# Downsampling's even samples by transposes, a scaled eviction and a GpSimd addition; attention's probabilities right behind the scores

## The chip, the cores and the metric

The kernel runs on one core of a Trainium2 chip. Its engines are named as the profile names them: PE (TensorE), with PEld for its weight loads, DVE (VectorE), ACT (ScalarE), POOL (GpSimd) and SP (which issues DMAs). Each works through its own list of instructions, and they meet at semaphores. The metric is the device time of one execution in microseconds. TensorE's clock has two levels, 2.4 and 1.2 GHz, which the profile shows as a granted clock of 1.00 and 0.50.

## What is computed

The input is eight images of 112 by 112 positions with 48 channels. Two blocks act on each image. In the first, window attention (7 by 7 windows, 3 heads of 32) with a channel gate is added, and then a quantized feed-forward layer. In the second, a "convolution" is added, which this change touches, and then another feed-forward layer:

```python
x = x + attention(ln(x));  x = x + ffn_A(ln(x))
xu = upsample(ln(x))                    # rfft2 of a zero-stuffed 224 x 224 image
h  = xu @ W1.T + b1;  h = c0 + c1 * h + c2 * h * h;  h = h @ W2.T + b2
x  = x + lowpass(h)[::2, ::2]           # rfft2 with the edge frequency at one half
x  = x + ffn_B(ln(x))
```

Both resamplings are separable, so each is a product with a fixed matrix along one axis and then along the other. Along one axis the low-pass at the kept positions equals half of the even sample plus a dense 112 by 112 matrix (`dnT`) times the odd samples.

## The kernel before

Every engine has one hand-written list, and the order in it is the order of the code. The images run as a pipeline: while image i is in the fine-grid stage, image i+1 has its feed-forward layer A and image i-1 its layer B interleaved into it. For each of the middle images all engines go through four stages:

- `attention`: 16 strips of 7 rows. PE's `attend` issues for a strip `scores` (line 1482), `tokens` of the next strip (seven transposes, 1447), `probs` of the strip before (twelve transposes, 1495), `queries_keys` of the next strip (1454, 1459), `outputs` of the strip before (1508), `project` of the one before that (1517) and `values` of the next (1470). DVE does for the strip the bias (830), the maximum (837), its subtraction (839), the pooling (861), the sum (843), the reciprocal (845) and the normalized probabilities (847). ACT evicts the products and does the exponential (1213). POOL prepares the next strips' normalized inputs (741, 746), which PE's `tokens` reads and whose buffer it frees.
- `fine`: the loop over 56 slices of the fine grid, which fills `zdn`, the low-passed grid along the first axis, in the arena: the even samples in `zdn[:, 0:H]`, the odd ones in `zdn[:, H:2H]`.
- `down`: the second axis, in NG = 12 groups of CG = 4 channels. PE transposes the odd samples of a group (`down_t`, 1712, into bank 0 or 2), ACT evicts them to `zT`, and PE multiplies `dnT` with `zT` (1720) and adds half of the even samples by four products with `half_s`, half of the identity (1722), all into bank 4 or 5 (`down_f`). DVE adds the bank to the input `xi` and writes `xr` (1138, semaphore `ta["x"]`). All is doubled: a group waits for the one two before it. PE's order is `down_t(k+1)`, then `down_f(k)`. DVE does the last pieces of layers A and B ahead of the first addition (`tail_1`) and behind the fourth and the seventh (`tail_2`, `tail_3`). POOL has no part.
- `turn`: PE's first product of the next upsampling (1767), evicted by ACT and DVE, with the statistics of a later image between.

An f32 product stands in the trace as two instructions of PE, a transpose as one. The SP queue reloads `xi` when `ta["x"]` has counted the last group.

Of the kernel before, what the change touches and what calls it, by code (L numbers as in the profile page):

```python
# [16 lines left out]
ALU = mybir.AluOpType  # L17
# [13 lines left out]
def build(nc, ins, out):  # L31
# [21 lines left out]
    with ctx:  # L53
        def sb(name, shape, dt=F32):
            return ctx.enter_context(nc.sbuf_tensor(name, shape, dt))
# [37 lines left out]
        junk = sb("junk", [1, 1])  # L93
        upT = sb("upT_s", [H, H2])
        dnT = sb("dnT_s", [W, W])
        half_s = sb("half_s", [W, W])
# [120 lines left out]
        ta = phase("ta", "t zt f x")  # L217
# [16 lines left out]
        def _(sp):  # L234
# [16 lines left out]
            for g in range(LT):  # L251
                load(0, g)
            loads = [(ident[:, :], ins["ident"]), (ones[:, :], ins["ones"]),
                     (upT[:, :], ins["upT"]), (dnT[:, :], ins["dnT"]), (half_s[:, :], ins["half"]), (wqkv[:, :], ins["wqkv"]),
                     (wout[:, :], ins["wout"]), (bout[:, :], ins["bout"].partition_broadcast(H)),
                     (boutc[:, :], ins["boutc"]), (bias[:, :, :], ins["mask"]), (gw[:, :, :], ins["gw"]), (gb[:, :], ins["gb"]),
                     (c_w1[:, :, :], ins["cW1"]), (c_w1n[:, :, :], ins["cW1n"]), (c_w2[:, :, :], ins["cW2"]),
# [41 lines left out]
        NLD = 16 * (17 + 8)  # L299


        def cols(t, n):
# [403 lines left out]
        def _(g):  # L706
# [68 lines left out]
            def stats(i):  # L775
                for t in range(LT):
                    la_center(g, i, t)

            stats(0)
            attention(0)  # L780
            stats(1)
            attention(1)
            fine(0, 1, None)
            stats(2)
            with g.Fori(1, B - 2) as i:
                attention(i + 1)
                fine(i, i + 1, i - 1)
                stats(i + 2)
            attention(B - 1)
            fine(B - 2, B - 1, B - 3)  # L790
            fine(B - 1, None, B - 2)
            g.wait_ge(ta["x"], B * NG + 1)
            g.sem_inc(s_apart, 1)
            ffn()
# [3 lines left out]
        def _(v):  # L798
# [332 lines left out]

            def down(i, j, b):
                tail_1(j, b)
                if b is not None:
                    v.wait_ge(fb["x"], b * FT + FT + 1)
                for k in range(NG):
                    v.wait_ge(ta["f"], i * NG + k + 2)
                    nc.vector.tensor_tensor(xr[:, :, k * CG:(k + 1) * CG].rearrange("p a b -> p b a"),
                                            xi[:, bass.ds((i & 1) * W, W), k * CG:(k + 1) * CG].rearrange("p a b -> p b a"),
                                            ps[0:H, 4 + k % 2, 0:CG * W].rearrange("p (b a) -> p b a", b=CG), ALU.add)\  # L1140
                        .then_inc(ta["x"], 1)
                    if k == 3:
                        tail_2(j)
                    if k == 6:
                        tail_3(j)
# [28 lines left out]
        def _(a):  # L1174
# [56 lines left out]

            def attend(n, t, par, first=False, last=False):

                if not last:
                    tokens(n + 1)
                if not first:
                    probs(n - 1)
                exps(n)
                if not last:
                    queries(n + 1)  # L1240
                    keys(n + 1)
                if not first:
                    outputs(n - 1, t - 1)
                if not last:
                    values(n + 1, 1 - par)
# [150 lines left out]
            def down(i, j):  # L1396
                for k in range(NG):
                    a.wait_ge(ta["t"], i * NG + k + 2)
                    if k > 1:
                        a.wait_ge(ta["f"], i * NG + k)  # L1400
                    copy(zT[:, k % 2, :], ps[0:H, 2 * (k % 2), 0:CG * W]).then_inc(ta["zt"], 1)
                    if j is not None and k == 1:
                        job_square(a, j * ROUNDS + FT + 1, (2, 3))
                    if j is not None and k == 5:
                        job_std(a, j * ROUNDS + FT + 1, (2, 3))
# [31 lines left out]
        def _(p):  # L1437
# [82 lines left out]
            def attend(n, par, first=False, second=False, third=False, last=False):  # L1520

                scores(n)
                if not last:
                    tokens(n + 1)
                if not first:
                    probs(n - 1, early=second or third)
                if not last:
                    queries_keys(n + 1)
                if not first:
                    outputs(n - 1, 1 - par)  # L1530
                if not first and not second:
                    project(n - 2)
                if not last:
                    values(n + 1)
# [171 lines left out]
                body(i, j, b, NBODY - 1, nxt=False)  # L1706

            def down_t(i, k):
                if k > 1:
                    p.wait_ge(ta["zt"], i * NG + k)  # L1710
                for c in range(CG):
                    x = nc.tensor.transpose(ps[0:H, 2 * (k % 2), c * W:(c + 1) * W], zdn[:, H:2 * H, k * CG + c],
                                            ident[0:W, 0:W])
                x.then_inc(ta["t"], 1)

            def down_f(i, k):
                p.wait_ge(ta["zt"], i * NG + k + 2)
                if k > 1:
                    p.wait_ge(ta["x"], i * NG + k)
                mm(ps[0:H, 4 + k % 2, 0:CG * W], dnT[:, :], zT[:, k % 2, :], start=True, stop=False)  # L1720
                for c in range(CG):
                    x = mm(ps[0:H, 4 + k % 2, c * W:(c + 1) * W], zdn[:, 0:H, k * CG + c], half_s[:, :],  # L1722
                           start=False, stop=(c == CG - 1))
                x.then_inc(ta["f"], 1)

            p.wait_ge(s_ld, NLD)
            p.wait_ge(s_cw, 3)
# [118 lines left out]
def layouts(a):  # L1846
# [3 lines left out]
    f32 = np.float32  # L1850
    up, down = filters(W)
    d = {"x": x, "ident": np.eye(128, dtype=f32), "ones": np.full((H, 1), 1.0 / (H * W), f32),
         "upT": np.concatenate([up[0::2], up[1::2]]).T, "dnT": down[:, 1::2].T, "half": 0.5 * np.eye(W, dtype=f32),
         "mask": window_masks(H // WS), "wqkv": two_halves(a["L0_conv_w_qkv"]), "boutc": a["L0_conv_b_out"][:, None], "pos": a["L0_conv_pos_emb"],
         "wout": a["L0_conv_w_out"], "bout": a["L0_conv_b_out"]}
    d["gw"] = np.stack([a[f"L0_conv_mlp{k}_w{j}"] for k in (1, 2) for j in (1, 2)], 1)
# [47 lines left out]
```

## Time and profile before

| | |
|---|---|
| median of three runs (lowest, highest) | 5008.59 us (5007.98, 5015.29) |
| the profiled execution | 5013.64 us |
| its span, first to last instruction | 5011.8 us |
| PE busy, mean granted clock | 4486.3 us (90%), 0.917 |
| DVE, ACT, POOL busy | 3569.7 us (71%), 3187.7 us (64%), 613.9 us (12%) |

The busy share is an average over the four stages, which have different limits, so each stage has to be read by itself: the timeline of one group or one strip, the busy time of each engine in that stretch, and the waits. "issue" in a wait is time in which the engine waited for nothing that the profile shows.

### The profile page before, as it was taken

Reading aid. Unit: us, or ns where it says so; the run is one execution under the profiler, and the core shown is the slowest. Engines: PE = TensorE matmul, PEld = TensorE weight load, DVE = VectorE, ACT = ScalarE, POOL = GpSimd, SP = SyncE. Lnnn points to the kernel's source line nnn. Section 1 sums busy time; section 2 is a strip of 40 time slices with the busy share of each in tenths; the row PEclk is TensorE's granted clock in tenths of the full one; section 3 lists DMA queues with packets and bytes.
Section 4 is the critical chain, followed back from the end, with each engine's and each line's share of the span. In section 5 each row is a group of like instructions: output and inputs, shape, how many; then the busy total and the mean of one; then the engine's idle time right before and its main releaser. Section 6 shows DMA issues by size and latency. Waiting matters only on the chain.

```text
span 5011.8 us, 146116 instructions
## 1 busy us (share of the span) xinstructions
PE 4486.3 (90%) x51384; PEld 2841.0 (57%) x51384; DVE 3569.7 (71%) x6691; ACT 3187.7 (64%) x5870; POOL 613.9 (12%) x928
## 2 busy tenths in 40 slices
PE   3836899898998999988999889998899899999997
PEld 2715655675556745476555765566555675556554
DVE  4777766686776867767776777768677686774555
ACT  3635667576774767756775567756677476774764
POOL 4101100110001100011000200002000110100103
PEclk9856999988998989988999889998899898999996
DMA  2000000000000000000000000010000000000000
GB/s 55 1 0 2 0 0 0 20 1 4 7 7 24 1 5 7 7 23 1 6 7 7 21 1 7 7 25 2 2 7 7 24 1 5 7 7 4 8 7 22
DMA packets 29299, 43.62 MB, mean 9 GB/s; under 512 B 10760, under 2 KB 24904, under 8 KB 29064
## 3 DMA queue, kind: packets, MB, share of 16 engines
q1 hardware_dynamic: 24752, 40.37, 3.2%
q8 instruction: 158, 2.59, 0.2%
q10 hardware_dynamic: 2744, 0.01, 0.0%
q14 instruction: 77, 0.63, 0.0%
q0 software_dynamic: 1568, 0.03, 0.0%
HBM read 21.10 MB, written 19.27 MB: 8 GB/s over the span
## 4 chain that ended last, share of the span: by engine, by line
PE 68%; DVE 17%; issue 8%; ACT 3%; DVEq 1%; POOL 1%; ACTq 1%; DMA 1%; POOLq 0%; SPq 0%
PE ps L1575 9%; PE ps L1577 9%; PE ps L1566 7%; PE ps L1586 7%; PE ps L1589 6%; PE ps L1605 4%; PE ps L1598 3%; PE ps L1482 3%; DVE scratch L839 3%; DVE mx L837 3%; PE ps L1722 3%; DVE scratch L830 3%; PE ps L1470 2%; PE ps L665 2%; PE ps L1720 2%
## 5 line engine op out<-in xcount | busy, mean ns | idle before, releaser
L927 DVE COPY us<-ps 128x448 f32<-128x448 f32 x448 | 279.9, 625 | 477.0 <-PE ps L1566 465.0
L1176 ACT ACTIVATE gs<-ps 128x448 f32<-128x448 f32 x448 | 244.0, 545 | 581.8 <-PE ps L1589 575.4
L1268 ACT ACTIVATE hs<-ps 128x448 f32<-128x448 f32 x896 | 440.2, 548 | 85.7 <-PE ps L1575 81.1
L1575 PE MATMUL ps<-us,c_w 49*128 49x448 f32 x1792 | 471.7, 604 | 9.1 <-DVE us L927 8.2
L1566 PE MATMUL ps<-upT_s,ysl 112*128 112x224 f32 x1792 | 443.1, 371 | 30.9 <-POOL ysl L752 28.5
L1577 PE MATMUL ps<-us,c_w 128*128 128x448 f32 x896 | 470.0, 607 | 0.0
L1176 ACT ACTIVATE scratch<-ps 128x512 f32<-128x512 f32 (+3 forms) x512 | 399.7, 808 | 68.9 <-PE ps L1495 56.0
L1586 PE MATMUL ps<-hs,c_w2q 128*64 128x448 f32 x1792 | 441.1, 571 | 0.0
L752 POOL COPY ysl<-arena 112x192 f32 (+1 forms) x448 | 156.2, 349 | 2266.2 <-PE ps L1566 2188.6
L1589 PE MATMUL ps<-he,c_w2q 128*64 128x448 f32 x1792 | 417.6, 545 | 0.0
L1566 PEld LDWEIGHTS ps<-upT_s,ysl 112*128 112x128 f32 x1792 | 333.9, 196 | 114.6 <-issue 82.8
L636 ACT ACTIVATE scratch<-ps 128x448 f16<-128x448 f32 x630 | 321.3, 541 | 32.7 <-PE ps L665 20.9
L1577 PEld LDWEIGHTS ps<-us,c_w 128*128 128x128 f32 x896 | 136.4, 192 | 301.9 <-issue 301.9
L1605 PEld LDWEIGHTS ps<-gT,dnT_s 112*112 112x112 f32 x896 | 121.4, 174 | 317.2 <-DVE gT L939 296.1
L1598 PE MATMUL ps<-ident_s,gs 128*112 128x128 f32 x1792 | 270.4, 273 | 7.0 <-ACT scratch L636 7.0
L1176 ACT ACTIVATE xT<-ps 48x392 f32<-48x392 f32 x256 | 134.4, 525 | 210.6 <-PE ps L1447 209.1
L939 DVE COPY gT<-ps 112x384 f32<-112x384 f32 x448 | 245.7, 548 | 29.8 <-PE ps L1598 29.8
L1176 ACT ACTIVATE he<-us 49x448 f32<-49x448 f32 x448 | 257.6, 575 | 13.4 <-DVE us L927 2.6
L1605 PE MATMUL ps<-gT,dnT_s 112*112 112x192 f32 x896 | 259.5, 372 | 5.2 <-DVE gT L939 5.2
L843 DVE TENSOR_REDUCE ls<-pr 128x24 f32<-128x1176 f32 x128 | 176.4, 1378 | 120.7 <-ACT pr L1213 120.7
L1271 ACT ACTIVATE he<-ps 64x448 f32<-64x448 f32 x448 | 242.1, 540 | 19.9 <-PE ps L1577 9.1
L1495 PE MATMUL ps<-ident_s,pr 128*128 128x128 f32 x1536 | 225.5, 305 | 29.4 <-DVE pr L847 29.3
(177 smaller groups left out, 9487.0 us busy)
## 6 DMA issues: line engine op xcount, KB each, us to landing
out<-ostage SPq DMA_DIRECT2D x91, 144.0 KB
xi<-in_x SPq DMA_DIRECT2D x24, 504.0 KB
xi<-in_x SPq DMA_DIRECT2D x8, 450.0 KB
out<-ostage SPq DMA_DIRECT2D x91, 19.5 KB
xi<-in_x SPq DMA_DIRECT2D x24, 68.2 KB
out<-xb SPq DMA_DIRECT2D x3, 504.0 KB
out<-ostage SPq DMA_DIRECT2D x91, 4.5 KB
arena<-in_pos ACTq DMA_DIRECT2D x49, 0.2 KB
```

What stands on the lines that cost most here:

```text
L636: nc.scalar.activation(S["h16"][:, k, :], ps[:, banks[1][k], 0:PAIRS * H], ACT.Copy).then_inc(L["h16"], 1)
L927: nc.vector.tensor_copy(us[:, :], ps[:, 0, 0:PW]).then_inc(ma["us"], 1)
L939: nc.vector.tensor_copy(gT[:, :].rearrange("p (r c) -> p r c", c=C), ps[0:W, 5, :].rearrange("p (r c) -> p r c", c=PAD)[:, :, 0:C]).then_i ...
L1176: return nc.scalar.activation(dst, src, ACT.Copy)
L1268: nc.scalar.activation(hs[:, par, k // 2, :], ps[:, 1 + k, 0:PW], ACT.Square)\
L1566: i = mm(ps[:, 0, x * W2:(x + 1) * W2], ysl[:, 2 * x:2 * x + 2, :].rearrange("p a b -> p (a b)"), upT[:, :], start=True, stop=True)
L1575: mm(ps[:, 1 + 2 * s, 0:PW], c_w1[rows, 2 * s, :], us[rows, :], start=True, stop=True)\
L1577: mm(ps[:, 2, 0:PW], c_w1[:, 1, :], us[:, :], start=True, stop=True).then_inc(ma["b"], 1)
L1586: mm(ps[PAD * s:PAD * s + PAD, 4, 0:PW], c_w2q[:, 0, :], hs[:, par, s, :], start=True, stop=False)
L1589: i = mm(ps[PAD * s:PAD * s + PAD, 4, 0:PW], c_w2q[:, 1 + s, :], he[:, par, s, :], start=False, stop=True)
L1598: i = nc.tensor.transpose(ps[0:W, 5, o:o + 128], gs[:, x * W2 + half * W:x * W2 + (half + 1) * W], ident[:, :])
L1605: mm(ps[0:W, 6, 0:RW], dnT[:, :], gT[:, RW:2 * RW], start=True, stop=True).then_inc(ma["d"], 1)
```

## The change

In `down` the four products with `half_s` go. PE transposes the even samples too (into bank 1 or 3), ACT evicts them with the factor 0.5 into a part of `hs` (a buffer of the fine stage that is free by then), POOL adds them to `xi` and writes `xr`, and DVE adds the bank to `xr` in place. The load of `half_s` goes as well. POOL's twelve additions stand behind its part of the fine stage and ahead of the statistics, and take over the wait for layer B's last addition, which reads the old `xr`. In `attention`, `probs` of the strip before moves right behind `scores` on PE and ahead of `tokens` on ACT, and `outputs` moves ahead of `queries_keys` on PE.

```diff
@@ gpsimd
+            def down(i, b):
+                if b is not None:
+                    g.wait_ge(fb["x"], b * FT + FT + 1)
+                for k in range(NG):
+                    g.wait_ge(ta["ze"], i * NG + k + 2)
+                    nc.gpsimd.tensor_tensor(xr[:, :, k * CG:(k + 1) * CG].rearrange("p a b -> p b a"),
+                                            xi[:, bass.ds((i & 1) * W, W), k * CG:(k + 1) * CG].rearrange("p a b -> p b a"),
+                                            hs[0:H, 0, k % 2, :].rearrange("p (b a) -> p b a", b=CG), ALU.add)\
+                        .then_inc(ta["xe"], 1)
...
                 fine(i, i + 1, i - 1)
+                down(i, i - 1)
                 stats(i + 2)
@@ vector, down
-                if b is not None:
-                    v.wait_ge(fb["x"], b * FT + FT + 1)
                 for k in range(NG):
+                    v.wait_ge(ta["xe"], i * NG + k + 2)
                     v.wait_ge(ta["f"], i * NG + k + 2)
...
-                                            xi[:, bass.ds((i & 1) * W, W), k * CG:(k + 1) * CG].rearrange("p a b -> p b a"),
+                                            xr[:, :, k * CG:(k + 1) * CG].rearrange("p a b -> p b a"),
@@ scalar, attend
+                if not first:
+                    probs(n - 1)
                 if not last:
                     tokens(n + 1)
-                if not first:
-                    probs(n - 1)
                 exps(n)
@@ scalar, down
                     copy(zT[:, k % 2, :], ps[0:H, 2 * (k % 2), 0:CG * W]).then_inc(ta["zt"], 1)
+                    a.wait_ge(ta["te"], i * NG + k + 2)
+                    if k > 1:
+                        a.wait_ge(ta["xe"], i * NG + k)
+                    nc.scalar.activation(hs[0:H, 0, k % 2, :], ps[0:H, 2 * (k % 2) + 1, 0:CG * W], ACT.Copy, scale=0.5)\
+                        .then_inc(ta["ze"], 1)
@@ tensor, attend
                 scores(n)
+                if not first:
+                    probs(n - 1, early=second or third)
                 if not last:
                     tokens(n + 1)
                 if not first:
-                    probs(n - 1, early=second or third)
+                    outputs(n - 1, 1 - par)
                 if not last:
                     queries_keys(n + 1)
-                if not first:
-                    outputs(n - 1, 1 - par)
@@ tensor, down_t and down_f
+                for o, done, free in ((1, "t", "zt"), (0, "te", "ze")):
+                    if k > 1:
+                        p.wait_ge(ta[free], i * NG + k)
+                    for c in range(CG):
+                        x = nc.tensor.transpose(ps[0:H, 2 * (k % 2) + 1 - o, c * W:(c + 1) * W],
+                                                zdn[:, o * H:(o + 1) * H, k * CG + c], ident[0:W, 0:W])
+                    x.then_inc(ta[done], 1)
...
-                mm(ps[0:H, 4 + k % 2, 0:CG * W], dnT[:, :], zT[:, k % 2, :], start=True, stop=False)
-                for c in range(CG):
-                    x = mm(ps[0:H, 4 + k % 2, c * W:(c + 1) * W], zdn[:, 0:H, k * CG + c], half_s[:, :],
-                           start=False, stop=(c == CG - 1))
-                x.then_inc(ta["f"], 1)
+                mm(ps[0:H, 4 + k % 2, 0:CG * W], dnT[:, :], zT[:, k % 2, :], start=True, stop=True).then_inc(ta["f"], 1)
@@ tensor, turn
+                    if k == 1:
+                        p.wait_ge(ta["ze"], i * NG + 1)
```

On PE, one strip of `attention`'s loop, before (a product counts once here):

```order
L1482 MATMUL ps<-scratch,qs 64x49 x48
L1443 REGISTER_ALU
L1447 MATMUL ps<-ident_s,xs 48x112 x7
L1495 MATMUL ps<-ident_s,pr 128x128 x12
L1454 MATMUL ps<-xT,wqkv_s 96x392 x2
L1459 MATMUL ps<-xT,wqkv_s 96x392 x2
L1508 MATMUL ps<-scratch 32x49 x48
L1517 MATMUL ps<-wout_s,scratch 112x48 x7
L1470 MATMUL ps<-wqkv_s,xT 64x96 x16
```

and now, where the line numbers have moved by 18:

```order
L1500 MATMUL ps<-scratch,qs 64x49 x48
L1513 MATMUL ps<-ident_s,pr 128x128 x12
L1461 REGISTER_ALU
L1465 MATMUL ps<-ident_s,xs 48x112 x7
L1526 MATMUL ps<-scratch 32x49 x48
L1472 MATMUL ps<-xT,wqkv_s 96x392 x2
L1477 MATMUL ps<-xT,wqkv_s 96x392 x2
L1535 MATMUL ps<-wout_s,scratch 112x48 x7
L1488 MATMUL ps<-wqkv_s,xT 64x96 x16
```

The twelve transposes of the probabilities (1495, now 1513) stand directly behind the scores, and the values of the next strip (1470, now 1488) still follow `project` (1517, now 1535), which now follows the queries and keys.

On PE, the start of `down`, behind the last product of the fine stage, before:

```order
L1605 MATMUL ps<-gT,dnT_s 112x192
L1712 MATMUL ps<-ident_s,arena 112x112 x8
L1720 MATMUL ps<-zT,dnT_s 112x448
L1722 MATMUL ps<-half_s,arena 112x112 x4
L1712 MATMUL ps<-ident_s,arena 112x112 x4
L1720 MATMUL ps<-zT,dnT_s 112x448
L1722 MATMUL ps<-half_s,arena 112x112 x4
```

and now, where 1731 is the transpose of odd and even samples and 1739 the product with `dnT`:

```order
L1623 MATMUL ps<-gT,dnT_s 112x192
L1731 MATMUL ps<-ident_s,arena 112x112 x16
L1739 MATMUL ps<-zT,dnT_s 112x448
L1731 MATMUL ps<-ident_s,arena 112x112 x8
L1739 MATMUL ps<-zT,dnT_s 112x448
```

A group has eight transposes and one product where it had four and five.

On ACT, the same place before, where 538 is a square for layer A and 555 its root:

```order
L642 ACTIVATE scratch<-ps 112x384
L1176 ACTIVATE zT<-ps 112x448 x2
L538 ACTIVATE scratch<-scratch 112x384
L1176 ACTIVATE zT<-ps 112x448 x4
L555 ACTIVATE st<-st 112x8
L1176 ACTIVATE zT<-ps 112x448 x6
L1176 ACTIVATE arena<-ps 112x4x224 x3
```

and now:

```order
L641 ACTIVATE scratch<-ps 112x384
L1189 ACTIVATE zT<-ps 112x448
L1418 ACTIVATE hs<-ps 112x448
L1189 ACTIVATE zT<-ps 112x448
L1418 ACTIVATE hs<-ps 112x448
L537 ACTIVATE scratch<-scratch 112x384
L1189 ACTIVATE zT<-ps 112x448
L1418 ACTIVATE hs<-ps 112x448
```

Each eviction to `zT` is followed by one to `hs`, and the square comes behind four evictions where it came behind two.

## Rows read from the trace of the kernel before

**Rows 1.** Windows, third `down` at full clock: engine busy in us (x instructions), PEclk, DMA

```profile
2135.20:2162.70 27.50, 27.50 (x148) 24.09 (x148) 12.55 (x18) 5.67 (x11) 0.00 (x0) 1.00 0.00 1
```

**Rows 2.** Timeline, one group of it: start us, length, engine line op xcount [idle <-releaser]

```profile
2145.13 0.55 PE L1712 MATMUL ps<-ident_s,arena 112*112 112x112 f32 x4
...
2145.51 0.92 PE L1720 MATMUL ps<-zT,dnT_s 112*112 112x448 f32 x2
...
2146.27 1.59 PE L1722 MATMUL ps<-half_s,arena 112*112 112x112 f32 x8
...
2147.70 0.56 PE L1712 MATMUL ps<-ident_s,arena 112*112 112x112 f32 x4
...
2148.01 0.98 DVE L1138 TENSOR_TENSOR xr<-xi,ps 112x448 f32<-112x448 f32 x1 [1.57 <-PE ps L1722]
```

**Rows 3.** Timeline, that `down`'s first transposes and the first products of `turn`

```profile
2130.12 1.74 PE L1712 MATMUL ps<-ident_s,arena 112*112 112x112 f32 x8 [0.76 <-ACT scratch L642]
...
2162.74 5.47 PE L1767 MATMUL ps<-upT_s,xb 112*112 112x224 f32 x27
```

**Rows 4.** Lines by form: xcount | busy us, mean ns of one | idle before

```profile
L1176 ACT ACTIVATE arena<-ps 112x896 f32<-112x896 f32 x48 | 80.8, 1682 | 70.1 <-PE ps L1767 70.1
...
L367 POOL TENSOR_TENSOR scratch<-xi,ln_m 112x1344 f32<-112x1344 f32 x32 | 78.2, 2444 | 680.6 <-DVE ln_m L356 637.6 <-DVE ln_s L362 43.1
```

**Rows 5.** Waits, whole span: us in total, times, longest us

```profile
DVE scratch L830 <- PE ps L1482: 59.9, 55, 7.9
...
PE ps L1470 <- ACT qs L1195: 42.1, 87, 1.9
```

**Rows 6.** Timeline, three strips of the third `attention`

```profile
1108.44 0.89 PE L1470 MATMUL ps<-wqkv_s,xT 48*64 48x96 f32 x32 [0.41 <-ACT qs L1195]
...
1109.37 1.39 DVE L847 TENSOR_TENSOR pr<-pr,rl 128x1176 f32<-128x1176 f32 x1
...
1109.55 1.24 PE L1482 MATMUL ps<-scratch,qs 32*64 32x49 f32 x96 [0.21 <-issue]
...
1110.78 0.83 PE L1447 MATMUL ps<-ident_s,xs 112*48 112x112 f32 x7
...
1111.45 1.48 PE L1495 MATMUL ps<-ident_s,pr 128*128 128x128 f32 x12
...
1112.82 1.51 ACT L1176 ACTIVATE scratch<-ps 128x1024 f32<-128x1024 f32 x2
...
1112.86 0.90 PE L1454 MATMUL ps<-xT,wqkv_s 48*96 48x392 f32 x4
...
1113.91 1.38 DVE L839 TENSOR_TENSOR scratch<-scratch,mx 128x1176 f32<-128x1176 f32 x1
...
1114.47 1.08 PE L1508 MATMUL ps<-scratch 49*32 49x49 f32 x96
...
1115.49 1.58 PE L1517 MATMUL ps<-wout_s,scratch 96*112 96x48 f32 x14
...
1117.39 1.53 PE L1470 MATMUL ps<-wqkv_s,xT 48*64 48x96 f32 x32 [0.33 <-ACT qs L1195]
...
1118.32 1.39 DVE L847 TENSOR_TENSOR pr<-pr,rl 128x1176 f32<-128x1176 f32 x1
...
1121.08 1.38 DVE L830 TENSOR_TENSOR scratch<-ps,bias_s 128x1176 f32<-128x1176 f32 x1 [0.96 <-PE ps L1482]
...
1122.06 2.57 PE L1495 MATMUL ps<-ident_s,pr 128*128 128x128 f32 x12
...
1123.74 0.75 POOL L741 TENSOR_TENSOR xa<-xi,ln_m 112x336 f32 x1 [0.49 <-POOL xs L746]
1123.91 1.82 DVE L839 TENSOR_TENSOR scratch<-scratch,mx 128x1176 f32<-128x1176 f32 x1
```

**Rows 7.** Windows, PE around those strips: busy us (x instructions), PEclk, DMA

```profile
1117.60:1124.20 6.60, 6.60 (x146) 0.50 0.00 0
1124.40:1154.80 30.40, 26.94 (x901) 1.00 0.00 1
```

More of the change, by code:

```diff
@@ L95, in build @@
         dnT = sb("dnT_s", [W, W])
-        half_s = sb("half_s", [W, W])
         wqkv = sb("wqkv_s", [128, 3 * INNER])
@@ L216, in build @@
         ma = phase("ma", "ysl a us uc b hs c gs t gt d z ul")
-        ta = phase("ta", "t zt f x")
+        ta = phase("ta", "t te zt ze xe f x")
         fz = phase("fz", "sum " + LN + "xf xq t xt h h16 hr hq y y16 yb x")
@@ L253, in _ @@
             loads = [(ident[:, :], ins["ident"]), (ones[:, :], ins["ones"]),
-                     (upT[:, :], ins["upT"]), (dnT[:, :], ins["dnT"]), (half_s[:, :], ins["half"]), (wqkv[:, :], ins["wqkv"]),
+                     (upT[:, :], ins["upT"]), (dnT[:, :], ins["dnT"]), (wqkv[:, :], ins["wqkv"]),
                      (wout[:, :], ins["wout"]), (bout[:, :], ins["bout"].partition_broadcast(H)),
@@ L298, in _ @@
                 sp.wait_ge(s_st[g], NX[g] + 1)
-        NLD = 16 * (17 + 8)
+        NLD = 16 * (16 + 8)
         def cols(t, n):
@@ L777, in stats @@
                     la_center(g, i, t)
+            def down(i, b):
[3 more added lines that the diff above has]
+                    g.wait_ge(ta["ze"], i * NG + k + 2)
+                    g.sem_inc(s_apart, 1)
+                    nc.gpsimd.tensor_tensor(xr[:, :, k * CG:(k + 1) * CG].rearrange("p a b -> p b a"),
+                                            xi[:, bass.ds((i & 1) * W, W), k * CG:(k + 1) * CG].rearrange("p a b -> p b a"),
+                                            hs[0:H, 0, k % 2, :].rearrange("p (b a) -> p b a", b=CG), ALU.add)\
+                        .then_inc(ta["xe"], 1)
             stats(0)
@@ L783, in _ @@
             fine(0, 1, None)
+            down(0, None)
             stats(2)
@@ L790, in _ @@
             fine(B - 2, B - 1, B - 3)
+            down(B - 2, B - 3)
             fine(B - 1, None, B - 2)
+            down(B - 1, B - 2)
             g.wait_ge(ta["x"], B * NG + 1)
@@ L1708, in down_t @@
             def down_t(i, k):
-                if k > 1:
-                    p.wait_ge(ta["zt"], i * NG + k)
-                for c in range(CG):
-                    x = nc.tensor.transpose(ps[0:H, 2 * (k % 2), c * W:(c + 1) * W], zdn[:, H:2 * H, k * CG + c],
-                                            ident[0:W, 0:W])
-                x.then_inc(ta["t"], 1)
+                for o, done, free in ((1, "t", "zt"), (0, "te", "ze")):
[5 more added lines that the diff above has]
+                    x.then_inc(ta[done], 1)
             def down_f(i, k):
@@ L1719, in down_f @@
                     p.wait_ge(ta["x"], i * NG + k)
-                mm(ps[0:H, 4 + k % 2, 0:CG * W], dnT[:, :], zT[:, k % 2, :], start=True, stop=False)
-                for c in range(CG):
-                    x = mm(ps[0:H, 4 + k % 2, c * W:(c + 1) * W], zdn[:, 0:H, k * CG + c], half_s[:, :],
-                           start=False, stop=(c == CG - 1))
-                x.then_inc(ta["f"], 1)
+                mm(ps[0:H, 4 + k % 2, 0:CG * W], dnT[:, :], zT[:, k % 2, :], start=True, stop=True).then_inc(ta["f"], 1)
             p.wait_ge(s_ld, NLD)
@@ L1852, in layouts @@
     d = {"x": x, "ident": np.eye(128, dtype=f32), "ones": np.full((H, 1), 1.0 / (H * W), f32),
-         "upT": np.concatenate([up[0::2], up[1::2]]).T, "dnT": down[:, 1::2].T, "half": 0.5 * np.eye(W, dtype=f32),
+         "upT": np.concatenate([up[0::2], up[1::2]]).T, "dnT": down[:, 1::2].T,
          "mask": window_masks(H // WS), "wqkv": two_halves(a["L0_conv_w_qkv"]), "boutc": a["L0_conv_b_out"][:, None], "pos": a["L0_conv_pos_emb"],
```

## The prediction

> **What bounds the kernel now.** I read the clock and busy shares by stage first, then one repetition of each stage, then the waits. In the 27.5 us of the third `down` that run at full clock PE has no gap: it is busy for all 27.50, while DVE has 12.55, ACT 5.67 and POOL nothing [rows 1]. One group shows what PE does [rows 2]: from the transposes of one group at 2145.13 to those of the next at 2147.70 are 2.57 us, of which the transposes have 2145.51 − 2145.13 = 0.38, the product with `dnT` 0.76 (to 2146.27) and the eight instructions with `half_s` 1.43 (to 2147.70). (The lengths printed there are longer, since ends of matmuls are modelled; I go by starts.) DVE waits 1.57 us of each group for those products. So `down` is bound by PE, its twelve groups run from 2130.12 to the first product of `turn` at 2162.74 [rows 3], and a group costs what PE's instructions cost.
>
> `attention` is different. A strip at full speed takes DVE 1118.32 − 1109.37 = 8.95 us from one normalization (L847) to the next, with DVE at work almost throughout [rows 6]: there the bound is DVE. What is lost stands in the waits: DVE waited 59.9 us in 55 stretches for `scores` [rows 5]. The timeline shows one of these [rows 6]: 0.96 us ahead of the bias (L830) at 1121.08, because PE's `values` began at 1117.39 and took 1.53 us where a strip before took 0.89. From 1117.60 to 1124.20 the granted clock was 0.50, and 1.00 again after 1124.40 [rows 7]. The stretch ahead of that fall held a whole `project` (1.58) and then a wait of PE for `qs` ahead of `values` (0.33 us) [rows 6]; there are 87 such waits with 42.1 us [rows 5].
>
> **The change, `down`.** PE loses 1.43 us of a group and gains four transposes, 0.38 [rows 2]: 2 × 0.38 + 0.76 = 1.52, with 0.01 us between pieces 1.54, a saving of 1.03. Walked through one stage: the first eight instructions ran at half clock in 1.74 us [rows 3], which holds eight transposes; by that, 16 cost about 3.3 us where the records overlap a little, the first product at half clock 2 × 0.76 = 1.52, and PE is at about 2134.9. Then come ten pairs of transposes (0.78) and eleven products (0.76), 16.2 us, to 2151.1 instead of 2162.74: 11.6 us less per stage. That holds while nobody else needs over 1.54 us for a group. DVE has one addition of 0.98 [rows 2] and its tails, covered since it now has 0.56 us spare in each of twelve groups and, behind the last one, the first products of `turn`. ACT has two evictions; eleven took at most 5.67 us [rows 1], so 1.1 us a group. The unknown is POOL, which gets an addition of 112x448 that POOL does nowhere in this form. From below: POOL's contiguous 112x336 took 0.75 [rows 6] and 112x1344 2.444 [rows 4], so 1.68 ns an element over a start of 0.19, which makes 0.94 for 448. From above: the order of axes is turned over here, and reads or writes with a step are dear elsewhere: the strided eviction of ACT took 1682 ns for 896 [rows 4], 1.88 ns an element, and DVE's turned addition 0.98 for 448, 2.18 an element [rows 2], where its straight ones took 1.38 or 1.39 for 1176 [rows 6], 1.18 an element. Contiguous POOL times 2.18/1.18 is 0.19 + 448 × 3.1 = 1.58; I take about 1.4, between them and nearer the top because both rows with steps are dear, and 1.9 as the upper end. By 1.4 POOL is under PE's 1.54 and the sum stands; at 1.9 a group would take 1.9.
>
> The Trainium skill's page "GPSIMD Engine Reference", section "7. Performance pitfalls for Q7 kernels", says that SBUF reads with a step over eight bytes cost about half as much again for each element; as an estimate that makes 0.19 + 448 × 1.68 × 1.5 ns = 1.32 us, and the sum would be the same. No row of this kernel shows it.
>
> POOL at work has a price for DVE. The subtraction L839, with both inputs in SBUF, took 1.82 us when a POOL operation was running as it started and 1.38 without one [rows 6]. DVE's group additions read PSUM and have only one input in SBUF, so I let them run free; but the pieces of the tails (one behind the fourth addition, four behind the seventh, of such operations) may each wait up to one POOL addition, so 0 to 5 × 1.4 = 7 us a stage. Part of it lies in DVE's spare time; I take 3. Net 11.6 − 3 = 8.6, in eight stages about **−68 us**.
>
> The rest of this part costs nothing: the eviction into `hs` has its buffer free (PE and ACT are the last to use it in the fine stage), the wait that `turn` gets is for the last eviction, behind the first of its products, which run on for 5.47 us [rows 3]; the load of `half_s` is one of many at the start. POOL's additions stand ahead of its statistics, so these start some 20 us later, but POOL had nothing to do in `down` [rows 1] and is busy for 12% of the span. Its wait for layer B's last addition is the one DVE had at the same place. SP's reload of `xi` still waits for the last `ta["x"]`.
>
> **The change, `attention`.** No work is added; the order changes. With `probs` ahead of `tokens` and `outputs` ahead of `queries_keys`, ACT's copies of them (two took 1.51 us together [rows 6]) come earlier and `qs` is ready later than before, but PE also asks for it later: from the normalization's end ACT's chain gives `qs` after about 6.5 us, and `project` ends at about 7.0. So the wait ahead of `values` goes, and the gap moves to the wait of `outputs` for the evicted probabilities, with `tokens` (0.67) between, so it no longer adds to a stretch that holds all of `project`. If the clock falls because of that pair, most falls go, and with them DVE's waits for late `scores`. Of the 59.9 us I take two thirds back, 40; the rest belongs to the first strips of each stage, whose clock is low from the stage before. Against this stands a longer loop of PE: by the starts of its pieces [rows 6], scores 1.23, `probs` 1.41, tokens 0.67, a wait of about 0.6 (the copies' 1.51 less tokens and some overlap), outputs 1.02, queries and keys 1.61, `project` 1.57 and values 0.89 make 9.00, against DVE's 8.95. PE then has no slack to catch up: I take 0.1 us a strip, 128 strips, 13 us. Net 40 − 13 = **−27 us**; bounds −60 (all waits go) and +13 (none goes).
>
> **Sum.** 5013.64 − 68 − 27 = 4918.6 on the profiled execution, which was 5.05 above the median of the three runs; on the median that is **4914**. A measurement of this kernel can tell about 0.2%, 10 us, from no change.
>
> **The rivals.**
> (a) *`attention` gives nothing.* PE's loop becomes the bound, or falls of the clock come from something else (a low clock at a stage's start is there already [rows 3]). For it: 9.00 against 8.95. Against: the wait stands right ahead of the fall. It gives 5008.6 − 68 + 0 to 13 = 4941 to 4954, say 4950.
> (b) *POOL becomes the bound of `down`.* With p us for one addition a stage takes 12p + 3 (the first transposes and an eviction at half clock) instead of some 21 us; at p = 2.2 it saves only 32.6 − 12 × 2.2 − 3 = 3.2, 26 in all, and the time is 5008.6 − 26 − 27 = 4956. At p = 2.45 `down` gives nothing, above it costs. For it: no POOL row has this form; against: twice the straight price would be needed. With (a) as well: 4995 to 5008, within 0.2% or just under.
> (c) *Slower: the clock falls in `down`.* A group is then mostly transposes. If these don't hold the clock up, PE runs it at half: a transposing pair 2 × 0.815 (eight in 1.74 at half clock, less the overlap) + 1.52 = 3.15 us against 2.57, 0.58 × 96 groups = +56, less 27 for `attention`: 5008.6 + 29 = 5037. It decides against the change in `down` from about two thirds of the groups at half speed, and against the whole from about four fifths. Against: in the stretch at 0.50 from 1117.60 to 1124.20 PE's last work was the twelve transposes L1495 (2.57 us at 1122.06), and the clock rose right behind them [rows 6, 7].
>
> The Trainium skill's page "TensorE: Matmul & The Clock Gate", section "Part 4: PE-mode transpose", says that the full clock does not engage for transposes, since they do not count as a busy PE in the same way; by that rule (c) is what happens, and its time is 5037. The trace disagrees so far: the clock went from 0.50 to 1.00 right behind 2.57 us of transposes at the end of that stretch [rows 6, 7].
>
> **How the numbers follow.** Chances: the forecast 0.58, with 4885 to 4945 as its own range (tails free, all waits of `attention` gone; or 7 us a stage lost to POOL and half the gain in `attention`); (a) 0.20; (b) alone 0.10; (a) and (b) together 0.03; (c) 0.05; better than all this, near 4875, 0.04. The likeliest is the forecast, 4914. The range 4870 to 4975 takes in the forecast, (a), (b) and the better case, and leaves out (c), (a) with (b) and the tails of the others, together under 2 in 10. Faster by over 0.2%: 0.58 + 0.20 + 0.10 + 0.04 = 0.92; within: 0.03; slower: 0.05.
>
> **What would show each step.** In `down`: group starts of PE 1.54 us apart with PEclk at 1.00 and `turn` some 21 us behind the first transpose; POOL's line of additions with a mean under 1.5 us and DVE's group additions released by PE, not by POOL. If they are 1.9 or 2.2 apart and PE or ACT waits for POOL, (b); if PEclk is 0.50 there, (c). DVE's tail operations lengthened while POOL runs show the price I put at 3 us. In `attention`: the waits of PE for `qs` ahead of `values` gone, those of DVE for `scores` down from 59.9 to about 20, and strips still 8.95 apart; if the strips are 9.05 or more or the 59.9 stays, (a). I am wrong about the clock's cause if the waits for `qs` go and the falls stay.

## The result and the profile after

The changed kernel takes 4919.83 us (median of four runs, 4918.68 to 4925.54), 0.9822 of the kernel before with a 95% interval of 0.9807 to 0.9838: about 92 us less. The forecast was 4914. Its profiled execution took 4919.85 us. The sum came out, but its two halves did not: from first transposes to `turn` (for the last image to the last addition) the eight stretches of `down` are 49.8 us shorter in all, where 68 were forecast, and the eight of `attention` (first to last scores) 41.5 us, where 27 were. What follows is about these two differences.

The page's busy times of the changed kernel:

```profile
PE 4347.8 (88%) x51000; PEld 2698.7 (55%) x51000; DVE 3640.5 (74%) x6691; ACT 3218.8 (65%) x5966; POOL 803.0 (16%) x1024
```

PE lost 138 us of busy time. DVE has exactly as many instructions as before and 71 us more busy time: some of them became longer, in `down` (32 us) and in `attention` (45 us; some others became a little shorter).

**`down`.** The timeline of the fourth one (start us, length, engine, line, operation, in brackets the idle time before and who ended it); 1731 are the transposes, 1739 the product, 784 POOL's and 1151 DVE's addition, 543 to 579 the tail of layer A (the small operations of DVE that finish its normalization), 1784 `turn`:

```profile
2697.55 0.94 PE L1731 MATMUL ps<-ident_s,arena 112*112 112x112 f32 x8
...
2698.33 0.92 PE L1739 MATMUL ps<-zT,dnT_s 112*112 112x448 f32 x2
...
2699.08 0.95 PE L1731 MATMUL ps<-ident_s,arena 112*112 112x112 f32 x8
...
2700.23 0.53 DVE L543 TENSOR_REDUCE st<-scratch 112x8 f32<-112x384 f32 x1
...
2700.93 1.37 DVE L547 SCALAR_TENSOR_TENSOR st<-st,epst 112x8 f32<-112x8 f32 x1 [0.17 <-DVE st L543]
...
2703.71 6.70 POOL L784 TENSOR_TENSOR xr<-xi,hs 112x448 f32<-112x448 f32 x5 [1.44 <-ACT hs L1418]
...
2705.99 0.18 DVE L559 RECIPROCAL st<-st 112x8 f32<-112x8 f32 x1
2706.20 0.24 DVE L561 SCALAR_TENSOR_TENSOR st<-st 112x8 f32<-112x8 f32 x1
...
2706.48 1.30 DVE L563 TENSOR_TENSOR st<-st 112x8 f32<-112x8 f32 x1
...
2707.82 1.29 DVE L565 SCALAR_TENSOR_TENSOR st<-st 112x8 f32<-112x8 f32 x1
...
2709.15 1.68 DVE L579 TENSOR_TENSOR xb<-scratch,st 112x384 f32<-112x384 f32 x1
2710.74 1.71 DVE L1151 TENSOR_TENSOR xr<-xr,ps 112x448 f32<-112x448 f32 x2
...
2711.78 1.80 PE L1739 MATMUL ps<-zT,dnT_s 112*112 112x448 f32 x2 [3.63 <-DVE xr L1151]
...
2713.38 1.70 PE L1731 MATMUL ps<-ident_s,arena 112*112 112x112 f32 x8
...
2717.86 2.40 PE L1784 MATMUL ps<-upT_s,xb 112*112 112x224 f32 x11
```

A group takes 2699.08 − 2697.55 = 1.53 us of PE, against 2.57 before [rows 2]. But three small operations of the tail (547, 563, 565), on eight elements a partition, take 1.3 to 1.4 us each: POOL's additions run one behind the other, 6.70 us for five, and each of these three ends within 0.05 us of the end of the addition that runs beside it; 579 ends 0.4 us behind one. DVE's addition for the eighth group comes 5.6 us behind the seventh, PE waits 3.63 us for a bank, and then it runs at half clock: a product and the transposes behind it 1.6 us apart where it was 0.75. The windows on either side (us, PE, PEld, DVE, ACT and POOL busy with counts, PEclk, DMA, GB/s):

```profile
2694.40:2700.60 6.20, 6.20 (x41) 4.56 (x40) 4.34 (x6) 4.32 (x9) 5.38 (x4) 1.00 0.01 3
...
2711.70:2717.80 6.10, 6.02 (x14) 3.40 (x15) 2.66 (x3) 1.09 (x2) 1.36 (x1) 0.50 0.00 0
```

In the first stretch eight transposes and one product alternate at a clock of 1.00. In all seven stretches that have a tail the clock falls 0.1 to 2.6 us behind the start of the eighth addition, and in the last one it does not fall. The groups of the lines (by form: count, busy us, mean ns of one, idle before):

```profile
L784 POOL TENSOR_TENSOR xr<-xi,hs 112x448 f32<-112x448 f32 x96 | 131.8, 1398 | 267.4 <-ACT hs L1418 264.5 <-issue 2.1
...
L1151 DVE TENSOR_TENSOR xr<-xr,ps 112x448 f32<-112x448 f32 x96 | 90.4, 957 | 53.3 <-PE ps L1739 42.1 <-POOL xr L784 11.2
...
L563 DVE TENSOR_TENSOR st<-st 112x8 f32<-112x8 f32 x34 | 13.6, 399 | 1.2
```

POOL's addition is 1.40 us. DVE's, which reads one input from PSUM, is not lengthened: 0.96, and 0.98 before [rows 2]. Of the 34 operations L563, seven stand in a `down` with a tail (the last image has none), and these took 1.29 or 1.30 us each; the other 27 took 0.17.

**`attention`.** One strip of the third, from normalization (861) to normalization; 1526 are `outputs`, 1535 `project`, 1488 `values`, 875 the pooling, 740 a POOL addition for the next strips; and then three rows of the waits (us in total, times, longest):

```profile
1105.39 1.38 DVE L861 TENSOR_TENSOR pr<-pr,rl 128x1176 f32<-128x1176 f32 x1
...
1109.62 1.08 PE L1526 MATMUL ps<-scratch 49*32 49x49 f32 x96 [0.58 <-ACT scratch L1189]
...
1110.51 1.41 POOL L740 TENSOR_TENSOR xa<-xi,ln_m 112x336 f32 x1 [0.49 <-POOL xs L745]
...
1111.23 1.05 DVE L875 TENSOR_TENSOR scratch<-scratch,xb 112x336 f32<-112x336 f32 x1
...
1112.12 1.58 PE L1535 MATMUL ps<-wout_s,scratch 96*112 96x48 f32 x14
...
1113.63 0.89 PE L1488 MATMUL ps<-wqkv_s,xT 48*64 48x96 f32 x32
...
1114.34 1.39 DVE L861 TENSOR_TENSOR pr<-pr,rl 128x1176 f32<-128x1176 f32 x1
```

```profile
PE ps L1526 <- ACT scratch L1189: 76.4, 117, 1.3
...
DVE scratch L844 <- PE ps L1500: 24.7, 13, 7.8
...
PE ps L1488 <- ACT qs L1208: 15.1, 16, 1.7
```

The wait of PE behind `project` is gone in the steady strip and stands ahead of `outputs` (0.58), DVE's wait for scores fell from 59.9 us in 55 to 24.7 in 13 [rows 5], and the strip still takes 8.95 us. Counted from the starts of DVE's subtraction, 92 of 120 strips take under 9 us (59 before), and the clock falls in none of them (25 falls before).

The pooling is what became longer here, 0.86 us in the mean where it was 0.50. It has two inputs in SBUF and now starts while POOL's addition 740 runs; that addition took 0.75 before [rows 6] and takes 1.41 here, where it starts beside DVE's subtraction. A strip does not become longer by it, because DVE's sum behind the pooling waits for the exponential: it starts 2.66 us behind the start of the subtraction, before (1113.91 to 1116.57) as now (1109.93 to 1112.59). DVE's waits for the exponential fell from 120.7 to 78.3 us.

### The profile page after: what moved, and what is told of

Same layout as the page of the kernel before. It is cut to its first block, busy times and chain, and to the rows that moved or that the text cites. A ratio compares the mean times of both kernels' runs of the same rounds, so it can differ in the third digit from the quotient of the medians.

```text
span 4918.0 us, 145877 instructions
## 1 busy us (share of the span) xinstructions
PE 4347.8 (88%) x51000; PEld 2698.7 (55%) x51000; DVE 3640.5 (74%) x6691; ACT 3218.8 (65%) x5966; POOL 803.0 (16%) x1024
## 4 chain that ended last, share of the span: by engine, by line
PE 59%; DVE 23%; issue 9%; ACT 5%; DVEq 1%; POOL 1%; ACTq 1%; DMA 1%; POOLq 0%; SPq 0%
PE ps L1593 9%; PE ps L1595 9%; PE ps L1584 7%; PE ps L1604 7%; PE ps L1607 6%; PE ps L1623 4%; PE ps L1616 3%; DVE scratch L853 3%; DVE mx L851 3%; DVE ls L857 3%; DVE scratch L844 3%; ACT pr L1226 3%; PE ps L664 2%; PE ps L678 2%; PE ps L682 2%
## 5 line engine op out<-in xcount | busy, mean ns | idle before, releaser
L1284 ACT ACTIVATE he<-ps 64x448 f32<-64x448 f32 x448 | 241.6, 539 | 19.9 <-PE ps L1595 9.2
L1286 ACT ACTIVATE he<-ps 64x448 f32<-64x448 f32 x448 | 240.9, 538 | 10.9
L1607 PEld LDWEIGHTS ps<-he,c_w2q 128*64 128x64 f32 x1792 | 129.8, 138 | 211.5 <-issue 188.5
```

Source lines behind the costliest of these rows:

```text
L1607: i = mm(ps[PAD * s:PAD * s + PAD, 4, 0:PW], c_w2q[:, 1 + s, :], he[:, par, s, :], start=False, stop=True)
```

## Experiments

**The halves apart.** One kernel has only the order of `attention`, the other only the new `down`.

> The reordering of `attention` alone, with `down` as before. My prediction had 27 us less (4985 or so). The trace of the changed kernel, read by stage, has the sixteen-strip stretches 41 us shorter in all: then 4970. If the stages only look shorter because the clock was carried over from a cooler or warmer stage in front, the two halves don't add up and this run is near 4985 or above.

Measured: 4969.76 us, 0.9925 of before (0.9904 to 0.9946), against 5010.48 on this chip: 41 us less. The strips are those of the changed kernel (mean 9.07 us, no fall).

> The new `down` alone, with `attention` in the order of before. My prediction had 68 us less (4944). The trace of the changed kernel has the eight stretches from the first transpose to `turn` 50 us shorter in all: then 4962. Theory: what is missing against 8 x 11.5 is the tail of layer A that DVE does between its additions, whose operations wait for POOL's running addition; the gap behind the seventh addition is then 5.6 us long here too.

Measured: 4944.25 us, 0.9865 (0.9840 to 0.9891): 66 us less in the median, as the prediction had it and not the 50 that the stretches gave. But its four runs lie between 4934 and 4964, and the profiled one is the slowest of them. In that one `down` is 46 us shorter than before, and the gap behind the seventh addition is 5.6 us as in the changed kernel. With the order of before in `attention` the time spreads (this run, and the kernel before on this chip, 5000 to 5028), with the new one it hardly does (4967 to 4974 for the order alone). The medians of the two halves add up to 107 us, where both together bring 92, so they can't be added to better than some 15 us; where the faster runs of the new `down` alone gain the rest no trace shows. That the order alone is worth 41 us stands; the worth of `down` I take from its stretches.

**POOL held back.** A wait is added to POOL, and nothing else changes:

```diff
@@ gpsimd, down
                 for k in range(NG):
+                    if j is not None and k == 8:
+                        g.wait_ge(jb["xn"], j * FT + FT + 1)
```

> The changed kernel with one more wait: POOL holds back its addition for the ninth group until DVE has finished the tail of layer A, which stays in one piece behind the seventh addition. Theory (the tail is slow because of POOL at work beside it): at most the first of its operations waits, the four later ones are back at 0.17 to 0.6 us, the gap behind the seventh addition is 1.8 to 3 us instead of 5.6, the clock holds, and the time is 4885 to 4900, although a wait was added. Rival (the tail is too much for DVE at that place): the added wait can only cost, 4920 to 4930.

Measured: 4880.83 us (4874.07 to 4883.65), 39 us below the changed kernel, by adding a wait. The timeline of the tail, at the place that it has in the changed kernel:

```profile
2105.65 0.20 DVE L559 RECIPROCAL st<-st 112x8 f32<-112x8 f32 x1
2105.89 0.23 DVE L561 SCALAR_TENSOR_TENSOR st<-st 112x8 f32<-112x8 f32 x1
...
2106.15 0.17 DVE L563 TENSOR_TENSOR st<-st 112x8 f32<-112x8 f32 x1
2106.35 0.17 DVE L565 SCALAR_TENSOR_TENSOR st<-st 112x8 f32<-112x8 f32 x1
...
2106.55 0.56 DVE L579 TENSOR_TENSOR xb<-scratch,st 112x384 f32<-112x384 f32 x1
...
2107.03 0.95 DVE L1153 TENSOR_TENSOR xr<-xr,ps 112x448 f32<-112x448 f32 x1
2107.44 5.35 POOL L786 TENSOR_TENSOR xr<-xi,hs 112x448 f32<-112x448 f32 x4 [1.35 <-DVE xb L579]
```

0.17, 0.17 and 0.56 where they were 1.30, 1.29 and 1.68: the work was never too much for DVE. The next addition follows 2.24 us behind the seventh, and the clock falls in none of the eight stretches.

**The tail spread out.** One or two of its operations behind the third, the fourth and the sixth to ninth addition, none moved off DVE (the sum and the variance behind the third and fourth, ScalarE's root one group earlier):

```diff
@@ vector, down
-                    if k == 3:
-                        tail_2(j)
-                    if k == 6:
-                        tail_3(j)
+                    tail_step(j, k)
...
+                if k == 5:
+                    v.wait_ge(jb["std"], rn + 2)
+                    nc.vector.reciprocal(r, w).then_inc(jb["rec"], 1)
...
+                if k == 6:
+                    v.wait_ge(jb["nt1"], rn + 2)
+                    nc.vector.tensor_tensor(w, w, r, ALU.mult).then_inc(jb["nt2"], 1)
...
+                if k == 8:
+                    job_xn(v, rn, FT - 1)
```

> The changed kernel with the tail of layer A spread out: instead of one operation behind the fourth and five behind the seventh group addition of DVE, one or two small ones behind each of the third to ninth (the root on ScalarE comes one group earlier). Theory (each small operation of DVE with two inputs in SBUF waits for the running addition of POOL, up to 1.4 us, and four in a row hold up PE, which then falls to half clock): one wait fits into the 0.57 us that DVE has spare in a group, since POOL's pause comes just ahead of DVE's next addition. Then the stretches of `down` are within 1.5 us of the last image's, which has no tail: 30 to 38 us less than the changed kernel, 4885. Rival (the tail is too much work for DVE, wherever it stands): no gain, within 5 us of 4920.

Measured: 4877.44 us (4875.12 to 4879.44). POOL was not held back (1.43 us an addition, 1.40 in the changed kernel), and the waits are still there, but each is short, because an operation that starts behind DVE's addition finds POOL's nearly done (1165 and 1168 are the lines 563 and 565 in their new place):

```profile
2688.53 0.47 DVE L1165 TENSOR_TENSOR st<-st 112x8 f32<-112x8 f32 x1
...
2689.00 0.98 DVE L1182 TENSOR_TENSOR xr<-xr,ps 112x448 f32<-112x448 f32 x1
...
2689.88 0.46 DVE L1168 SCALAR_TENSOR_TENSOR st<-st 112x8 f32<-112x8 f32 x1
2690.35 0.97 DVE L1182 TENSOR_TENSOR xr<-xr,ps 112x448 f32<-112x448 f32 x1
```

**No POOL.** The even samples are transposed into the bank of the product, which is accumulated onto them:

```diff
@@ tensor, down_t and down_f
+                for c in range(CG):
+                    mm(ps[0:H, FB[k % 4], c * W:(c + 1) * W], zdn[:, 0:H, k * CG + c], ident[0:W, 0:W],
+                       start=c == 0, stop=False, is_transpose=True)
...
+                mm(ps[0:H, FB[k % 4], 0:CG * W], dnT[:, :], zT[:, k % 2, :], start=False, stop=True).then_inc(ta["f"], 1)
@@ scalar, down
+                    nc.scalar.activation(zT[:, k % 2, :], ps[0:H, 2 * (k % 2), 0:CG * W], ACT.Copy, scale=2.0)\
```

> `down` without POOL: the even samples are transposed straight into the bank in which the product with `dnT` is then accumulated (four banks in turn), the odd ones are evicted with the factor 2, and DVE does xr = 0.5 x bank + xi in one operation. ACT's second eviction and POOL's addition are gone; PE and DVE have as much to do as in the changed kernel, and the tail stands behind the fourth and seventh addition as there. Theory (POOL's addition is what lengthens the tail's operations): they are back at 0.17 to 0.6 us, the group behind the seventh addition takes under 2.2 us, the clock does not fall, and the time is 35 to 42 us below the changed kernel, about 4880. Rival (too much work for DVE): the gap of 5.6 us stays and so does the time, 4915 to 4925.

Measured: 4878.78 us (4873.09 to 4879.49). The tail, in one piece and at its old place, is fast:

```profile
2685.39 0.17 DVE L564 TENSOR_TENSOR st<-st 112x8 f32<-112x8 f32 x1
2685.59 0.17 DVE L566 SCALAR_TENSOR_TENSOR st<-st 112x8 f32<-112x8 f32 x1
...
2685.80 0.56 DVE L580 TENSOR_TENSOR xb<-scratch,st 112x384 f32<-112x384 f32 x1
...
2686.27 1.90 DVE L1138 SCALAR_TENSOR_TENSOR xr<-ps,xi 112x448 f32<-112x448 f32 x2
```

Three edits that have only the meeting of POOL's additions and the tail in common bring 39 to 42 us (0.9729 to 0.9740 of before, each on its chip, against 0.9822), and the clock falls in `down` in none of the three. `down` takes 20.0 to 21.6 us here for the images 2 to 7 (26.5 to 27.8 in the changed kernel).

**The wait behind `project`, put back.** In the changed kernel PE's `values` also wait for the keys' eviction:

```diff
@@ tensor, values
                 p.wait_ge(at["qs"], n + 2)
+                p.wait_ge(at["kb"], n + 2)
```

> The changed kernel, where PE's values of the next strip wait for the eviction of the keys as well as for that of the queries (the scores behind them wait for both in any case). It ends 0.34 us behind `project` in the trace of the changed kernel, so PE stands still again right behind `project`, as it did in the kernel before. Theory (it is this wait, next to a whole `project`, after which the clock falls): falls to half clock come back among the strips, about half of the strips take over 9 us, and the time goes up by some 40 us, to 4960. Rival 1 (what counts is only how early the scores come): every strip is later by the same 0 to 0.35 us at a clock of 1.00, 4920 to 4965 with hardly a fall. Rival 2 (the wait is harmless): 4920.

Measured: 4970.66 us (4966.90 to 4974.87), 51 us more than the changed kernel and 46 more when each is taken against the kernel before on its own chip: about as much as my theory said, but in the main not in its way. PE's timeline (1536 is `project`, 1489 `values`, 1527 `outputs`), and then the window around it:

```profile
1110.38 1.58 PE L1536 MATMUL ps<-wout_s,scratch 96*112 96x48 f32 x14
1112.34 0.89 PE L1489 MATMUL ps<-wqkv_s,xT 48*64 48x96 f32 x32 [0.38 <-issue]
...
1117.24 1.08 PE L1527 MATMUL ps<-scratch 49*32 49x49 f32 x96 [0.66 <-ACT scratch L1189]
...
1119.74 1.58 PE L1536 MATMUL ps<-wout_s,scratch 96*112 96x48 f32 x14
1121.62 0.89 PE L1489 MATMUL ps<-wqkv_s,xT 48*64 48x96 f32 x32 [0.30 <-issue]
```

```profile
1100.00:1125.00 25.00, 22.77 (x693) 18.63 (x690) 23.08 (x23) 18.52 (x33) 5.29 (x5) 1.00 0.00 0
```

The wait is back at its old size (0.30 to 0.38), and in this window the clock stays at 1.00. A strip takes 9.25 us (the median from the seventh on) instead of 8.95, some 0.3 × 120 = 36 of the 46 us. That is rival 1: PE's loop has no slack in the new order, so a wait in it lengthens each strip. But falls come back too: six in 120 strips, where the changed kernel has none and the kernel before 25. All six stand from the seventh strip of a stage on, each within 1.5 us behind the wait. From there on 6 of 66 such waits at full clock are followed by a fall; in the kernel before it is 12 of 61. In the first six strips it is none of 36, against 10 of 26. So from the seventh strip on falls come and go with the wait in either order, in the new one more seldom.

**The wait taken out of the kernel before.** ScalarE evicts the queries ahead of the exponential, and nothing else moves:

```diff
@@ scalar, attend
+                if not last:
+                    queries(n + 1)
                 exps(n)
                 if not last:
-                    queries(n + 1)
                     keys(n + 1)
```

> The kernel before with one thing moved: ScalarE evicts the queries of the next strip ahead of the exponential, which waits for DVE's subtraction at that time anyway. PE's order and `down` are as before. PE's wait for `qs` behind `project` should go, since the queries' product is done some 2 us ahead of the subtraction's end. Theory (that wait, in this order of PE's work, is what the clock falls after): the falls among the strips go from 25 to under 5, over 80 of 120 strips take under 9 us, and the time is 35 to 45 us below the kernel before, 4970. Rival (what counts is that `outputs` stands directly ahead of `project`, or how early the scores come): the wait goes, the falls stay above 15, and the time stays within 15 us of the kernel before.

Measured: 4986.38 us, 0.9947 of before (0.9933 to 0.9961; ten runs, 4978.84 to 5000.00): 26 us, between the two theories. The strips tell why. From the seventh strip of a stage on, 24 of 72 took over 9 us before; here it is none of 72, and their time beyond 8.945 us each goes from 18.0 us in all to 0.0 (three falls remain, in the last strip of a stage, and lengthen no strip). There the falls that cost time went with the wait. In the first six strips the falls stay (14, against 13 before): each of the 14 comes in a pause of PE of 0.27 us or more or less than 2 us behind one, six times a pause still ahead of or within `values`, eight times one ahead of or within the scores. The timeline of PE ahead of one of them (1518 is `project`, 1471 `values`, 1483 the scores):

```profile
1033.64 1.57 PE L1518 MATMUL ps<-wout_s,scratch 96*112 96x48 f32 x14
1035.14 0.89 PE L1471 MATMUL ps<-wqkv_s,xT 48*64 48x96 f32 x32
1036.70 1.83 PE L1483 MATMUL ps<-scratch,qs 32*64 32x49 f32 x96 [0.67 <-issue]
```

Here PE pauses 0.67 us behind `values` for no reason that the profile shows, and the clock falls at 1036.9. The wait for `qs` is gone from the whole trace; the pauses of the first strips have another source.

**Half a reordering.** `probs` early without `outputs` early, and the other way round:

> The kernel before, with `probs` moved behind the scores on PE and ahead of `tokens` on ACT, but `outputs` left behind the queries and keys. Theory: PE then waits for the tokens' eviction, which stands behind ACT's copies of the probabilities, with nothing to do in between, 1 to 1.5 us a strip; the loop of PE becomes 9.6 to 10 us against DVE's 8.95: slower than before, 5040 to 5100. Rival (this half alone brings the gain): 4970.

> The kernel before, with `outputs` moved ahead of the queries and keys on PE and nothing else moved. Theory: PE waits for ACT's copies of the probabilities directly behind `probs`, some 2 us a strip, and its loop becomes over 10 us: slower than before by 100 to 200 us, 5110 to 5210. Rival (this half alone brings the gain): 4970.

Measured: 5131.8 us, 1.0229 of before (1.0182 to 1.0276), and 5210.59 us, 1.0378 (1.0335 to 1.0421). The first is worse than I had expected, the second at the upper end; a strip takes 10.5 and 11.3 us in the mean. Their largest waits of PE in a strip:

```profile
PE ps L1454 <- ACT xT L1176: 176.1, 128, 1.5
```

```profile
PE ps L1508 <- ACT scratch L1176: 167.1, 121, 1.7
```

Either move alone puts PE directly in front of an eviction, of the tokens or of the probabilities, that ScalarE has not reached. Both together leave the 0.58 us above. The clock also falls among the strips of both (19 and 35 times).

**Best of both.** The `down` that sums in PSUM, the order of before in `attention`, and the early eviction of the queries:

> The kernel whose `down` sums in PSUM, with `attention` in the order of before and the queries evicted ahead of the exponential. Theory: the moved eviction is worth as much as the reordering of the change, so this is within 8 us of the run with the change's order, 4870 to 4886. Rival: the change's order is needed, and this is 35 to 45 us slower, near 4918.

Measured: 4867.09 us (4863.29 to 4878.32), 0.9713 of before (0.9683 to 0.9743), the lowest median of all. Against the version with the change's order (0.9717 to 0.9759) the intervals overlap, so that it is better is likely and not shown; that the moved eviction does about as much as the change's reordering, once `down` is short, is: the rival had it near 4918. With the long `down` it brought 26 us and the reordering 41. What the trace shows of this is that the first six strips of a stage have 4 falls here and had 14 there; why is not shown.

## Why the prediction came out as it did

- **A group of `down` is bound by PE and costs 1.54 us:** right. Starts are 1.53 to 1.55 us apart, PEclk is 1.00, and the last image, which has no tail, is 33.45 − 21.93 = 11.5 us shorter, against 11.6 forecast.
- **POOL's addition at about 1.4 us:** right, 1.40 in the mean, nearer the turned rows than the straight price of 0.94. DVE's additions waited 42.1 us for PE and 11.2 for POOL, so POOL did not become the bound. The estimate from the Trainium skill's page "GPSIMD Engine Reference", section "7. Performance pitfalls for Q7 kernels" (reads with a long step cost half as much again), was 1.32; the trace agrees within 0.08.
- **Rival (c), the clock falling over transposes:** did not happen. In 2694.40 to 2700.60 the clock was 1.00 with half of PE's time in transposes. What the page "TensorE: Matmul & The Clock Gate" of the Trainium skill, section "Part 4: PE-mode transpose", says of them did not show in this kernel.
- **"I take 3" us a stage for the tail that meets POOL:** here a term of the sum was too small. It was 5 to 7 us in the images 2 to 7 (11.6 less 4.8 to 6.2), close to the upper end that I had worked out and not taken. I had counted waits and said that part lies in DVE's spare time. In truth the operations depend on each other and stand in one piece, so each starts under a new addition and waits for nearly all of it: 1.1 us each three times behind the seventh addition, 1.2 behind the fourth. The delay reaches PE through the banks (3.63 us of waiting, and 0.4 behind the fourth addition), and PE then runs at half clock: from 2711.78 to 2717.86 are 6.1 us for three products and a group's transposes, 3 × 0.76 + 0.78 = 3.1 at full clock. So some 4 us are waiting and 3 are the clock, for which the sum had no term; my upper end of 7 counted waits alone, and that it is so close is chance. Three experiments show the cause.
- **The mechanism of that price,** DVE waiting with two inputs in SBUF while POOL works, was right: the reduction, the reciprocal and the addition that reads PSUM are not lengthened beside the same POOL additions. The Trainium skill's page "SBUF — State Buffer", section "SBUF: two separate sides", says the same: DVE and GpSimd share ports that one holds for a whole instruction, and a DVE operation with two inputs in SBUF needs them while a GpSimd operation reads SBUF. The rows agree. The same meeting in `attention` (the pooling) was not in the prediction, and cost no strip anything.
- **`attention` −27:** too small by 14. The 40 us were nearly right: DVE's waits for `scores` fell by 59.9 − 24.7 = 35.2 us. The other term was not: I had taken 13 us for a longer loop of PE, and the strip stayed at 8.95, so that the whole came to 41 (41 alone, 41.5 in the stretches; where the 6 us beyond the 35.2 stand I have not traced). That PE has no slack was right: the strips paid for the wait that was put back. But its loop of 9.00 was a sum of starts with a guessed wait, at least 0.05 us too high, and the 0.1 us a strip that I took from it was not there.
- **The clock falls because PE waits right behind `project`:** only partly right. From the seventh strip of a stage on it holds: taking the wait out of the order of before takes the falls from 12 to 3 (and those 3 cost nothing), and putting it back into the new order brings them from none to 6. In the first six strips it does not hold: in the order of before the falls stay without the wait (13 and 14), in the new order there are none with it. There the order decides, or what the order does to PE's other pauses; which of the neighbours of `project` matters (`outputs` directly ahead of it, before), and what causes the pauses of the first strips, is open. That the new order also removes the falls there is measured, its reason is not shown. These counts are from one profiled execution of each kernel.

The two missed terms, 18 us too hopeful and 14 too careful, nearly cancelled. That the total came out within 6 us is luck to that extent.

## What to carry to other kernels

When work goes to POOL, list every DVE operation with two inputs in SBUF that runs in the same stretch, count up to a whole POOL instruction for each one in a dependent chain, and follow the delay through the double buffers to PE, whose clock then has its own price. Spread such a chain, one operation for each POOL instruction, or hold POOL back for a moment: here a wait that was added made the kernel 39 us faster. Before a whole order is changed, look which wait PE meets in it: once `down` was short, one early eviction did about as much here as the reordering of `attention`.

## What was not expected of the hardware

A transpose can open an accumulation in a PSUM bank: a product added onto four transposed blocks gave the sum, with no eviction and no addition for them, and PE's group stayed at 1.53 us. The last four operations of the tail, from 561's start to the next addition, took 4.5 us beside POOL (2706.20 to 2710.74) and 1.1 with POOL held back (2105.89 to 2107.03). DVE and POOL held each other up in `attention` as well: POOL's addition 740 took 1.41 us where it had taken 0.75, and the pooling behind it 1.05 where it had taken 0.50. And of two waits of PE of about the same size, 0.3 to 0.4 us in the median behind the same `project`, the one in the order of before was followed by a fall of the clock in 22 of 87 cases, the one in the new order in 6 of 102.
